# A three-layer GNN on one core: the stores of the layer inputs go from ScalarE's DMA queue to SyncE's

## The diff under test

SyncE waits for the relus of a pair and stores it to `input_dram`, ahead of its wait for the low piece and the table store of that pair. ScalarE waits and stores no more. Counts, semaphores and sizes of the transfers are the same.

```diff
-            def stores(layer):
+            def stores(layer, staged):
                 to = table[layer].rearrange("(b p) f -> p b f", p=P)
 
                 def store(n, u, t, count):
+                    sp.wait_ge(staged, pairs_to(u, t) * 2)
+                    sp.dma_start(input_dram[layer][ds(n, count)].rearrange("a p c -> p a c"),
+                                 h_stage[:, u:u + count].rearrange("p a j c -> p a (j c)")
+                                 ).then_inc(s_input_out[u // 2], 16)
                     sp.wait_ge(s_low, n + (layer * CHUNKS + count))
                     v = u % ROW_DEPTH
                     sp.dma_start(to[:, ds(n * 2, 2 * count), :],
...
-            stores(1)
+            stores(1, s_h)
             load_units(1)
...
-            stores(2)
+            stores(2, s_h2)
             load_units(2)
...
             def relu_and_keep(layer, staged, made):
-                def store_input(n, u, t, count):
-                    act.wait_ge(staged, pairs_to(u, t) * 2)
-                    act.dma_start(input_dram[layer][ds(n, count)].rearrange("a p c -> p a c"),
-                                  h_stage[:, u:u + count].rearrange("p a j c -> p a (j c)")).then_inc(s_input_out[u // 2], 16)
-
                 def pair(n, u, t, count):
                     relu_pair(layer, n, u, t, count, staged, made)
-                    store_input(n, u, t, count)
                     if not (isinstance(n, int) and n == 0):
```

## The computation

```python
def _sage_conv(x, src, dst, Wl, bl, Wr):
    agg = segment_sum(x[src], dst, num_segments=N)
    deg = segment_sum(ones_like(dst), dst, num_segments=N)
    mean = agg / maximum(deg, 1.0)[:, None]
    return mean @ Wl + bl + x @ Wr

h = relu(layernorm(x))
h = _sage_conv(h, src, dst, Wl0, bl0, Wr0)
h = relu(batchnorm(h, g0, b0))
h = _sage_conv(h, src, dst, Wl1, bl1, Wr1)
h = relu(batchnorm(h, g1, b1))
out = x + _sage_conv(h, src, dst, Wl2, bl2, Wr2)
```

## Baseline

| | |
|---|---|
| time before, median of 3 runs | 4295.71 us (4283.52 to 4296.4) |
| the profiled execution | 4295.71 us, span 4293.9 us |
| PE busy | 2789.6 us (65%) |
| POOL busy | 3176.6 us (74%) |
| DVE busy | 1991.7 us (46%) |
| ACT busy | 720.2 us (17%) |
| DMA | 815.71 MB, mean 190 GB/s |
| HBM written | 150.96 MB |

### One profiled run, no edit

One profiled execution on the slowest core, in us unless ns is written; L12 is line 12 of the kernel. 1 busy time (PEld: TensorE's weight loads), 2 busy tenths in 40 slices (PEclk: granted clock), 3 DMA queues, 4 the chain that ended last, 5 costly groups with the idle time before them and its releaser, 6 DMA issues.

```text
span 4293.9 us, 73595 instructions
## 1 busy us (share of the span) xinstructions
PE 2789.6 (65%) x21596; PEld 1563.3 (36%) x21596; DVE 1991.7 (46%) x5383; ACT 720.2 (17%) x1875; POOL 3176.6 (74%) x3073
## 2 busy tenths in 40 slices
PE   3133556665555776397888888887675666666665
PEld 1012223332222333375444444444562333333332
DVE  6546778887675777654222222222552222222223
ACT  4000224444442000153000000000040000000002
POOL 5778888888887777526777777777837777777777
PEclk6567888887677888698999999999797888788785
DMA  6322344445556666328888888887666666666665
GB/s 191 98 78 66 86 118 137 119 140 151 150 153 215 220 207 207 114 92 303 268 265 269 271 263 269 272 267 267 194 222 196 189 197 194 187 198 194 189 195 186
DMA packets 507626, 815.71 MB, mean 190 GB/s; under 512 B 60759, under 2 KB 377193, under 8 KB 506378
## 3 DMA queue, kind: packets, MB, share of 16 engines
q1 hardware_dynamic: 348698, 441.59, 31.5%
q0 software_dynamic: 142336, 346.20, 27.0%
q10 hardware_dynamic: 16496, 26.75, 1.7%
HBM read 663.35 MB, written 150.96 MB: 190 GB/s over the span
## 4 chain that ended last, share of the span: by engine, by line
POOL 25%; PE 24%; issue 23%; DVE 11%; DMA 11%; DVEq 3%; ACT 1%; SPq 1%; ACTq 0%; POOLq 0%
POOL ring L752 24%; PE ps L1206 12%; DMA ring<-table,idx_now 8%; DVE area L1550 4%; PE ps L1036 3%; DVE big L1413 3%; PE ps L1050 2%; PE ps L1251 2%; DVEq L1416 2%; DMA table<-area 2%; PE ps L1166 1%; PE ps L1173 1%; DVEq L1413 1%; DVE wrong L1438 1%; DVE area L1441 1%
## 5 line engine op out<-in xcount | busy, mean ns | idle before, releaser
L752 POOL DMA_INDIRECT ring<-table,idx_now x2688 | 2907.5, 1082 | 843.4 <-issue 783.6
L1413 DVE TENSOR_TENSOR big<-big,ps 128x32 f32 (+1 forms) x2688 | 533.6, 199 | 1876.0 <-PE ps L1036 1365.8
L1206 PE MATMUL ps<-area 128*128 128x512 f16 (+2 forms) x5292 | 1305.6, 404 | 3.2 <-ACT big L945 3.2
L1036 PE MATMUL ps<-onehot,ring 128*128 128x32 bf16 x10560 | 367.0, 179 | 1098.9 <-issue 552.9
L1036 PEld LDWEIGHTS ps<-onehot,ring 128*128 128x128 bf16 x10560 | 336.7, 98 | 1254.8 <-issue 1169.2
L1206 PEld LDWEIGHTS ps<-area 128*128 128x128 bf16 x5292 | 528.1, 105 | 606.7 <-issue 208.7
L1550 DVE TENSOR_TENSOR area<-iota_code,area 128x1024 f16<-128x1024 f16 (+4 forms) x544 | 622.0, 1202 | 52.5 <-PE ps L1050 51.5
L1050 PE MATMUL ps<-area 128*128 128x392 f16 x2112 | 505.5, 402 | 179.6 <-DVE area L1550 179.6
L882 ACT ACTIVATE idx_now<-idx_all 128x4 int32 (+3 forms) x620 | 127.5, 207 | 2862.2 <-PE ps L1036 2640.9
L895 ACT ACTIVATE big<-ps 128x392 f16<-128x392 f32 x736 | 350.6, 499 | 355.0 <-PE ps L1050 351.6
L1050 PEld LDWEIGHTS ps<-area 128*128 128x128 f16 x2112 | 227.6, 115 | 417.0 <-DVE area L1550 199.4
(11 more groups left out here) (146 smaller groups left out, 1763.9 us busy)
## 6 DMA issues: line engine op xcount, KB each, us to landing
edge_count<-big SPq DMA_DIRECT2D x23, 3136.0 KB, 13.4
area<-edge_count SPq DMA_DIRECT2D x98, 736.0 KB
area<-edge_count SPq DMA_DIRECT2D x98, 704.0 KB
ring<-table,idx_now POOLq DMA_INDIRECT x2688
area<-table SPq DMA_DIRECT2D x98, 384.0 KB
big<-edge_count SPq DMA_DIRECT2D x37, 768.0 KB
ring<-input SPq DMA_DIRECT2D x98, 256.0 KB, 2.6
input<-ring ACTq DMA_DIRECT2D x48, 512.0 KB, 3.5
```

What stands on the lines that cost most here:

```text
L752: pool.indirect_dma_start(out=row_of(layer, g * n + j), out_offset=None, in_=table[layer][:, :], in_offset=bass.IndirectOffsetOnAxis(ap=id ...
L1036: last = nc.tensor.matmul(to[:, m * W:(m + 1) * W], piece_of(layer, k, q, m), onehot[:, k, :], start=(q == 0), stop=(q == PIECES - 1))
L1206: last = nc.tensor.matmul(dense_ps(layer, f, k)[:, 0:(end - h) * HB].rearrange("p (h c) -> p h c", c=HB), unit_rows[b][layer][:, s, piece: ...
L1413: V.tensor_tensor(sums, sums, step, ALU.add).then_inc(s_acc[layer], 1)
```

## Forecast, written ahead of the run

The prediction took waits on store landings in the table stages of layers 1 and 2 as the bound, with DMA near its limit. Longer loops add +25 and +27, about +50 us: 4345 us, range 4300 to 4375.

## Timing with the edit

Run time went up by 1.0%.

The kernel with the change takes 4336.53 us (median of 4 runs, 4329.8 to 4338.95), the kernel before 4291.09 us (median of 4) beside it: a ratio of 1.0105, 95% interval [1.0083, 1.0127], or 45 us slower.

A forecast was written before the change was run, and what follows sets the result against it.

The forecast's parts named there:

- the old loop: Layer 1's table stage, two pairs: 7.7 us of eviction 0.61, subtractions 0.68, 0.60, 0.61, table store landing 4.3.
- The loop of layer 1: Layer 1's table stage: two pairs take 9.75 us against 7.7, times 12, +25 us.
- a relu of 1.5 us: Both table stages: ScalarE's relu, formerly hidden, waits for the input store to land and adds 1.5 us to the loop.
- The landing: Layer 1's new loop: table store and input store land in a row, 1280 KB instead of 768, about 5.0 us.
- VectorE's part: Layer 1's new loop: two subtractions on VectorE, 1.3 us.
- Relus and evictions: Layer 1's new loop, on ScalarE: relu 1.5 us and evictions 1.2 us.
- the two issues: Layer 1's new loop: two store issues on the sync queue, 0.75 us.
- The loop of layer 2: Layer 2's table stage: 0.84 + 0.75 + about 4.0 + 1.5 + 0.8 = 7.9 us against 5.6, times 12, +27.
- The bytes in front: Both new loops: the input store lands behind the table store, 1280 KB in a row instead of 768.
- The saving on ScalarE: 50 issues of 0.38 us leave ScalarE; on the path only in layer 2's stage, 25 x 0.38 = 9.5 us at most.
- The bandwidth: Both table stages: DMA engines 0.85 and 0.91 busy at 310 GB/s, so already near their limit.
- The strongest counter-case: Four stage buffers cover the delay, one queue lands stores sooner, layer 2 shows saved issues: about 4286 us; no separate chance.

## Afterwards

### Why the prediction was right: a late issue made a longer loop

**The main cause.** Number the pairs of chunks p, p+1 and so on. The change put the input store of pair p+1 behind SyncE's wait for the low piece of pair p, the last of the three pieces of the table row. VectorE makes that piece only after ScalarE's eviction of pair p+2. The relus of pair p+5 reuse the buffer of pair p+1, so they wait for its store to land, and they stand ahead of the eviction of pair p+4. So a loop over two pairs arose, 9.82 us long in layer 1, where the old loop over the table store took 7.7 us. The stage of layer 1 grew by 27.3 us and that of layer 2 by 21.6 us. With both stores still on the one queue and the input store issued one pair earlier, the kernel took 4274.86 us, against 4336.53 with the change. With SyncE's code as changed and the low piece made two chunks after the rest instead of four, it took 4272.26 us. Both stretch the same loop over three pairs, and in both the loss is gone. The second makes the table store earlier as well, and what that is worth in the kernel before was not measured; the first changes SyncE's order alone.

**The direction and the size.** 4345 us were forecast, +50; 4336.53 were measured, +45. Against the median of 4286.14 us that 13 later executions of the kernel before gave, it is +50. By stages the forecast was +25 and +27 us, and the traces show +27.3 and +21.6: one stage was put too low and the other too high, and part of the agreement is that these cancel.

**The loop of layer 1.** The forecast was 9.75 us for two pairs; the trace shows 9.82 in one turn and 9.98 as the mean of eight. The mechanism was right, and a relu of 1.5 us does join the loop: the relus begin only when the input store has landed. The single terms were less exact than their sum. The landing was put at 5.0 us and took 4.46. The working given for it, 4.3 us and 512 KB more at 310 GB/s, comes to 6.0. VectorE's part was put at 1.3 us and took 2.03, because the last eviction had ended at 1948.61 us, but VectorE was at the rest and low piece of the chunk before until 1949.36. The rows of the kernel before already showed 2.5 us for this part, from the end of the eviction at 1945.80 to the end of the last subtraction at 1948.32 us. The forecast counted three subtractions there, with which its terms for the old loop come to 6.8 us and not 7.7; the trace has four. Relus and evictions (2.7 against 2.49) and the two issues (0.75 against 0.84) were near. That the errors cancel to 0.07 us is luck.

**The loop of layer 2.** The forecast was 7.9 us for two pairs against 5.6, 12 times over, +27 us. The old period was right: 2.83 us a pair. The new one came out a little shorter, 3.86 us a pair instead of 3.95, and it did not bind from the start. The first six steps, with buffers still free at the start, lost only 2.1 us together. The 18 after them lost 1.03 us each, 18.5 us, and the end of the stage, from the last relus on, 1.0 us more: +21.6.

**The bytes in front.** That the landing of 1280 KB in a row counts was right: with the late input store issued ahead of the table store, two pairs of layer 1 took 8.38 us instead of 9.82, and the kernel 4304.86 us. What was left of the loss came from the lateness.

**The saving on ScalarE.** The forecast gave it 9.5 us at most, in layer 2 alone, and nothing in layer 1. This step missed. With the stores three pairs earlier on SyncE's queue, which leaves only the move off ScalarE, the kernel took 4271.76 us against 4286.14 before, 14.4 us less; layer 2's stage was 5.5 us shorter and layer 1's 7.0 us shorter. In layer 2, 2.80 us a pair less an issue of 0.38 would be 2.42, but relus started 2.63 us apart (3154.80 to 3191.64 us, 14 pairs), with the DMA engines busy throughout (a share of 1.02 as the trace counts it). In layer 1 they started 3.57 us apart (1928.12 to 1963.78 us, 10 pairs) instead of 3.85 (1930.68 to 1961.51 us, 8 pairs). With the input store one pair earlier it was 3.56 us, and with the low piece sooner 3.55, whichever store ScalarE waited for, at DMA shares of 0.97 to 1.01. So what sets the pace in the faster kernels is, by these rows, the rate of the DMA engines and no longer a loop; no run changed the bytes to test it. In layer 1 the table store, which is in the old loop of 7.7 us, lands in 3.8 us instead of 4.4. The shared queue by itself does not do that: with both stores on SyncE's queue and the late input store in front, it landed in 4.4 us as before. How much the order and how much the more even issue times do was not separated.

**The bandwidth.** The forecast took DMA shares of 0.85 and 0.91, at 310 GB/s, as near the limit. They were not: with the input store one pair earlier the stages moved 350 and 347 GB/s, at shares of 0.97 and 1.00. That is where the unforecast gain of layer 1 had room.

**The strongest counter-case.** It held that the four stage buffers would cover the delay after all, at 4286 us. Four buffers cover it when the store is a pair earlier (4274.86 us), not as the change has it.

The Trainium skill's page "DMA: Bandwidth & Descriptors", section "Issuing engines are not separate DMA queues", says that starting DMAs on several engines "will only save the time on the sequencer it takes to initiate the DMA". The runs agree in so far as the shared queue cost nothing: with the input stores on it and three pairs earlier, the kernel took 4271.76 us against 4286.14 us before. The 45 us of the change came from where the store stood among SyncE's waits and issues.

### What to carry to other kernels

An issuing engine works through its waits in order, so a store put behind another's wait goes out no sooner than that wait ends, however long its own data have been ready: in the slow kernel the input store issued at 1951.48 us had its relus done at 1937.15. Before a DMA is moved, write down what its landing releases, how many buffers lie between, and where the wait ahead of it sits in that ring; if the ring closes over fewer turns than the landing and the work need, the order costs more than the move saves. Here the right place was one or more pairs earlier. It turned a loss of 45 us into a gain of 11 to 14 us, each against the kernel before as timed beside it.

### What the runs showed of the hardware beyond this

The two stages of the kernel before, with stores on both queues, moved 310 and 313 GB/s, and looked near their limit at DMA shares of 0.85 and 0.91. With both stores on SyncE's queue and the input store one pair earlier, 350 GB/s at a share of 0.97 were seen in the stage of layer 1, and 365 GB/s at 1.01 with the low piece made sooner. The shares of before were those of a loop bound by latency, with room of a tenth or more left.

How long a store of layer 1 took to land changed with the order of the stores and the rate, and the number of queues alone did not change it (medians from 1900 to 1965 us). With two queues, the table stores of 768 KB landed in 4.4 us and the input stores of 512 KB in 2.9. With both on one queue and the input store issued first, the figures were the same. With both on one queue, the table store issued first and the input store a pair or three pairs earlier, they were 3.8 and 4.5 us. At 365 GB/s, with the low piece made sooner and the same order of the two, they were 4.3 and 5.0 us.
